# Graph attention: two tiles masked by one pass, in place, in a ring of eight tiles

### Which function is being tuned?

```python
# first layer (the last is the same with H = 8, then elu and a small MLP)
seq = (x @ W_seq).reshape(N, H, DH)
score1 = jnp.einsum('nhd,d->hn', seq, a1)
score2 = jnp.einsum('nhd,d->hn', seq, a2)
scores = leaky_relu(score1[:, :, None] + score2[:, None, :], 0.2)
scores = scores + (1.0 - adj)[None, :, :] * MASK_VAL
attn = softmax(scores, axis=-1)
hidden = jnp.einsum('hij,jhd->ihd', attn, seq).reshape(N, D)
```

### Which lines change?

`Wt` becomes a ring of eight tiles, and `Pt` is gone: VectorE masks two neighbouring tiles by one pass, in place in the ring. ScalarE now waits for the products that used its slot eight tiles earlier, and TensorE waits once per pair. VectorE's wait for the products is gone. To make room, the head results `hid` are written over the values `V`, and `cb` moves to the space that `V` had. In a head, ScalarE moves the sums of the head before after six ReLUs instead of four, and VectorE's `finish` comes after ten tiles instead of six.

```diff
--- before.py
+++ after.py
@@ -219,9 +219,9 @@
     W = core.take(KD * D, m.w).rearrange("p (k d) -> p k d", k=KD)
     a1, a2 = core.take(D), core.take(D)
     w12 = core.take(KD * 2 * H).rearrange("p (k h) -> p k h", k=KD)
-    V = core.take(T * D, m.big_c).rearrange("p (t d) -> p t d", t=T)
-    hid = core.take(T * D, m.big_b).rearrange("p (t d) -> p t d", t=T)
-    s_rows, c_rows = core.take(N, m.big_b), core.take(N)
+    V = core.take(T * D, m.big_b).rearrange("p (t d) -> p t d", t=T)
+    hid = V
+    s_rows, c_rows = core.take(N, m.big_c), core.take(N)
     hT = core.take(2 * KD * BANK).rearrange("p (u k n) -> p u k n", u=2, k=KD)
     X = core.take(T * D, m.ring).rearrange("p (t d) -> p t d", t=T)
     hs = core.take(2 * D).rearrange("p (u d) -> p u d", u=2)
@@ -231,9 +231,9 @@
     tops, rowtop, rowmax, parts = core.take(H), core.take(1), core.take(1), core.take(QUARTERS)
     recip = core.take(T)
     Vs = core.take(2 * T * (DH + Q)).rearrange("p (u t e) -> p u t e", u=2, t=T)
-    cb = core.take(2 * N, m.ring).rearrange("p (u n) -> p u n", u=2)
-    Wt = core.take(2 * N).rearrange("p (u n) -> p u n", u=2)
-    Pt = core.take(2 * N).rearrange("p (u n) -> p u n", u=2)
+    cb = core.take(2 * N, m.big_c).rearrange("p (u n) -> p u n", u=2)
+    SLOTS = 8
+    Wt = core.take(SLOTS * N).rearrange("p (s n) -> p s n", s=SLOTS)
     ns = core.take(nb * BANK, m.w).rearrange("p (b n) -> p b n", b=nb)
     sums = lambda par, b: core.bank(nb * par + b)
     spans = [slice(c * TC, (c + 1) * TC) for c in range(QUARTERS)]
@@ -300,7 +300,7 @@
             gather(1, 1)
             with pool.Fori(1, H // 2) as p:
                 for u in range(2):
-                    pool.wait_ge(mm_done, p * (2 * T) + (u * T - T + 2))
+                    pool.wait_ge(mm_done, p * (2 * T) + (u * T - T + SLOTS))
                     gather(p * 2 + u, u)
 
         @block.scalar
@@ -343,20 +343,20 @@
             def head(h, par, before):
                 act.wait_ge(c_in[par], (h - par) * 8 + 16)
 
-                def relu(jt, v):
-                    act.wait_ge(prob_done, h * T + (jt + 1))
+                def relu(jt):
+                    act.wait_ge(mm_done, h * T + (jt + 1))
                     g = G[:, jt, bass.ds(h, 1)]
-                    nc.scalar.activation(Wt[:, v], cb[:, par], ACT.Relu, bias=-1.0, scale=g).then_inc(relu_done, 1)
-
-                for jt in range(4):
-                    relu(jt, jt % 2)
+                    nc.scalar.activation(Wt[:, jt % SLOTS], cb[:, par], ACT.Relu, bias=-1.0, scale=g).then_inc(relu_done, 1)
+
+                for jt in range(SLOTS - 2):
+                    relu(jt)
                 if before:
                     move_sums(h - 1, 1 - par)
-                for jt in range(4, T):
-                    relu(jt, jt % 2)
+                for jt in range(SLOTS - 2, T):
+                    relu(jt)
 
             def move_sums(h, par):
-                act.wait_ge(mm_done, h * T + (T + 2))
+                act.wait_ge(mm_done, h * T + (T + SLOTS))
                 act.wait_ge(turned, h + 1)
                 for b in range(nb):
                     last = nc.scalar.activation(ns[:, b], sums(par, b), ACT.Copy)
@@ -439,7 +439,6 @@
             nc.vector.tensor_tensor(S[:, :, 0:H], S[:, :, H:2 * H], tops.unsqueeze(1).broadcast_to([P, T, H]),
                                     ALU.subtract).then_inc(diff_ready, 1)
 
-            dve.sem_inc(prob_done, 2)
             dve.sem_inc(fin_done, 2)
             dve.wait_ge(m.adj_loaded, 16 * T * m.adj_loads)
 
@@ -457,18 +456,18 @@
                 last.then_inc(fin_done, 1)
 
             def head(h, par, before):
-                def prob(jt, v):
-                    dve.wait_ge(relu_done, h * T + (jt + 1 + 2 * T))
-                    dve.wait_ge(mm_done, h * T + (jt + 1))
-                    nc.vector.scalar_tensor_tensor(Pt[:, v], Wt[:, v], 1.0, m.adj[:, jt], ALU.add, ALU.mult) \
+                def prob(jt):
+                    pair = Wt[:, jt % SLOTS:jt % SLOTS + 2, :]
+                    dve.wait_ge(relu_done, h * T + (jt + 2 + 2 * T))
+                    nc.vector.scalar_tensor_tensor(pair, pair, 1.0, m.adj[:, jt:jt + 2, :], ALU.add, ALU.mult) \
                         .then_inc(prob_done, 1)
 
-                for jt in range(6):
-                    prob(jt, jt % 2)
+                for jt in range(0, 10, 2):
+                    prob(jt)
                 if before:
                     finish(h - 1, 1 - par)
-                for jt in range(6, T):
-                    prob(jt, jt % 2)
+                for jt in range(10, T, 2):
+                    prob(jt)
 
             heads_in_pairs(dve, head)
             finish(H - 1, 1)
@@ -534,7 +533,7 @@
             pe.wait_ge(diff_ready, 1)
             pe.wait_ge(v_moved, T)
 
-            pe.sem_inc(mm_done, 2)
+            pe.sem_inc(mm_done, SLOTS)
             pe.sem_inc(turned, 1)
 
             def turn(h, par):
@@ -547,13 +546,14 @@
                 last.then_inc(turned, 1)
 
             def head(h, par, before):
-                def products(jt, v):
-                    pe.wait_ge(prob_done, h * T + (jt + 3))
+                def products(jt):
+                    if jt % 2 == 0:
+                        pe.wait_ge(prob_done, h * (T // 2) + (jt // 2 + 1))
 
                     for b in range(nb):
                         for i in range(IB):
                             last = nc.tensor.matmul(sums(par, b)[i * Q:(i + 1) * Q, :], Vs[:, par, jt, b * Q:(b + 1) * Q],
-                                                    Pt[:, v, i * BANK:(i + 1) * BANK], start=False, stop=False,
+                                                    Wt[:, jt % SLOTS, i * BANK:(i + 1) * BANK], start=False, stop=False,
                                                     skip_group_check=True)
                     last.then_inc(mm_done, 1)
 
@@ -564,7 +564,7 @@
                     nc.tensor.matmul(sums(par, b), m.zeros[:, 0:P], m.zeros[:, :], start=True, stop=False,
                                      skip_group_check=True)
                 for jt in range(T):
-                    products(jt, jt % 2)
+                    products(jt)
                     if before and jt == 3:
                         turn(h - 1, 1 - par)
                     if degree and not before:
```

### Where does the old version spend its time?

One profiled execution on the slowest core, in us unless ns is written; L12 is line 12 of the kernel. 1 busy time (PEld: TensorE's weight loads), 2 busy tenths in 40 slices (PEclk: granted clock), 3 DMA queues, 4 the chain that ended last, 5 costly groups with the idle time before them and its releaser, 6 DMA issues. The chain is left out here.

```text
span 3758.4 us, 39933 instructions
## 1 busy us (share of the span) xinstructions
PE 3242.3 (86%) x14945; PEld 1373.5 (37%) x15000; DVE 2755.3 (73%) x3658; ACT 2194.2 (58%) x2135; POOL 242.7 (6%) x184
## 2 busy tenths in 40 slices
PE   7788888796599999896699999859999998899978
PEld 3212121153244444442344444424444443322226
DVE  4799999875999999837999999644233334388864
ACT  2788888634788888615798988313111111377743
POOL 1011111021000000000000000020000000011100
PEclk9999999996799999996899999979999999999989
DMA  6100000021012111113011111030111112200011
GB/s 151 36 34 22 33 22 29 33 76 37 14 26 33 34 30 29 28 37 123 23 34 34 43 42 34 28 140 1 48 42 42 42 42 70 69 24 23 22 62 45
DMA packets 118867, 163.17 MB, mean 43 GB/s; under 512 B 38520, under 2 KB 72184, under 8 KB 113592
## 3 DMA queue, kind: packets, MB, share of 16 engines
q1 hardware_dynamic: 81104, 136.29, 10.6%
q0 software_dynamic: 37632, 25.17, 4.6%
HBM read 157.05 MB, written 29.56 MB: 50 GB/s over the span
## 5 line engine op out<-in xcount | busy, mean ns | idle before, releaser
L204 PE MATMUL banks<-arena 128*128 128x512 f32 (+6 forms) x4560 | 1641.9, 515 | 138.6 <-ACT arena L1205 57.4
L204 PEld LDWEIGHTS banks<-arena 128*128 128x128 f32 (+4 forms) x4560 | 750.0, 181 | 969.2 <-issue 794.3
L1190 ACT ACTIVATE arena<-arena 128x2048 uint8<-128x2048 f32 x472 | 940.0, 1999 | 85.6 <-DVE arena L1093 72.1
L463 DVE SCALAR_TENSOR_TENSOR arena<-arena 128x2048 f32<-128x2048 f32 x384 | 890.1, 2346 | 78.0 <-PE banks L555 48.4
L555 PE MATMUL banks<-arena 128*32 128x512 f32 x7168 | 832.1, 599 | 111.9 <-DVE arena L463 111.7
L349 ACT ACTIVATE arena<-arena 128x2048 f32<-128x2048 f32 x384 | 769.7, 2006 | 189.7 <-DVE arena L463 175.7
L1075 DVE SCALAR_TENSOR_TENSOR arena<-arena 128x2048 bf16<-128x2048 f32 x276 | 648.6, 2350 | 1.3
L555 PEld LDWEIGHTS banks<-arena 128*32 128x32 f32 x7168 | 196.0, 109 | 707.0 <-DVE arena L463 381.2
L967 PE MATMUL banks<-arena 128*128 128x512 bf16 (+1 forms) x1249 | 416.0, 485 | 2.8 <-issue 1.1
L967 PEld LDWEIGHTS banks<-arena 128*128 128x128 bf16 (+1 forms) x1280 | 173.8, 139 | 202.5 <-issue 123.9
L953 PE MATMUL banks<-arena 64*128 64x512 f32 x256 | 152.8, 749 | 81.3 <-ACT arena L1184 75.8
(11 more groups left out here) (165 smaller groups left out, 2065.4 us busy)
## 6 DMA issues: line engine op xcount, KB each, us to landing
arena<-adjT POOLq DMA_DIRECT2D x48, 512.0 KB, 14.1
arena<-c SPq DMA_DIRECT2D x24, 1024.0 KB, 4.7
arena<-adjT SPq DMA_DIRECT2D x16, 1024.0 KB, 6.2
arena<-adj SPq DMA_DIRECT2D x16, 1024.0 KB, 5.1
arena<-x SPq DMA_DIRECT2D x12, 1024.0 KB, 13.3
x<-arena SPq DMA_DIRECT2D x32, 256.0 KB, 2.0
y<-arena SPq DMA_DIRECT2D x32, 256.0 KB, 2.4
arena<-L_U SPq DMA_DIRECT2D x4, 1024.0 KB, 12.0
```

Source lines behind the costliest of these rows:

```text
L204: last = nc.tensor.matmul(out, lhsT, rhs, start=(n == 0), stop=(n == len(pairs) - 1))
L463: nc.vector.scalar_tensor_tensor(Pt[:, v], Wt[:, v], 1.0, m.adj[:, jt], ALU.add, ALU.mult) \
L1190: nc.scalar.activation(out[i % 2][:, :], Es[u][:, :], func, bias=tables[u][:, MINUS, h:h + 1], accum_out=total[u]).then_inc(acc_ready, 1)
```

### How long did it take before?

| | before |
|---|---|
| time, median of 3 runs | 3758.82 us |
| the profiled execution's own time | 3760.29 us |
| its span in the profile | 3758.4 us |
| TensorE matmul busy | 3242.3 us (86%) |
| VectorE busy | 2755.3 us (73%) |
| ScalarE busy | 2194.2 us (58%) |
| GpSimd busy | 242.7 us (6%) |
| mask passes (line 463) | 116.7 to about 739 us, and 3272 to about 3628 us |

### Faster or slower?

Change in run time: -0.64%.

The changed kernel takes 3735.77 us (median of 4 runs, 3733.55 to 3736.07) against 3759.19 us for the kernel before beside it: a ratio of 0.9936, 95% interval 0.9919 to 0.9953, or 23.4 us by the medians. The profiled executions span 3758.4 us before and 3731.7 us after, 26.7 us apart: the profiled one before took 1.1 us more than its median, the one after 2.2 us less.

What follows compares the result with a forecast made beforehand. The prediction took VectorE to bound the first attention and TensorE the second. It summed 3758.8 us, less 17 in the first, plus 3 in the second, to about 3745 us, range 3735 to 3756.

Steps and rivals of the forecast that it cites:

- merging: First attention: one pass of 4096 elements for two of 2048, eight pairs in about 15 heads, saves 16 to 19 us.
- the waits: First attention: the ring of eight removes most of VectorE's 5.1 us idle per 400, some 5 us over the attention.
- The first attention as bound by VectorE: First attention, 16 heads: mask pass busy 387.4 of 400 us, so one tile costs what VectorE needs for it.
- The pass's fixed part: VectorE's mask pass: fixed part about 0.2 us, partly overlapping the neighbouring pass, so 0.13 to 0.16 us saved per pair.
- The later start and the longer tail: First attention: first pass waits for two relus, 2 us more; two tiles of products follow the last pass, about 2 us.
- The second attention: Second attention, bound by TensorE: starts about 4 us later, regains perhaps 1 to 4 us of waits; 3 us in the sum.
- The way to end slower: Products in bursts lower TensorE's clock, or in-place masking costs VectorE 5% per element, 27 us: about 3772 us; slower 0.06.

### Why the prediction came out right, and for another reason than it gave

The main cause of the measured 23.4 us is that the change breaks the hand-over loops between engines that two buffers had tied together. It is only to a small part the work saved by merging: with single passes kept and four buffers on both sides, the kernel took 3723.33 us, 35 us less than before, and with the change's ring of eight kept and only the merging undone it took 3720.09 us, 15.7 us less than the changed kernel. By the figures in the points below, the buffers brought about 18 us in the first attention and 6 us in the second; merging brought about 9 us in the first and lost 3.5 us there and 4 us in the second by later starts and a longer tail. The sum, about 25.5 us, is close to the 26.3 us by which the two attentions got shorter in the profiled executions.

The forecast of 3745 us lay 9.2 us above the measured 3735.77 us, and the range, 3735 to 3756 us, held by 0.8 us. That it held was partly luck: merging was put at 16 to 19 us and brought 9, the waits were put at 5 us and a few more in the second attention and brought about 24, and the two errors point opposite ways. The sum also took the cautious end of both its parts, since its own terms give 17 to 20 us gained in the first attention and 0 to 3 us lost in the second.

- **The first attention as bound by VectorE.** The prediction read this from a VectorE that was busy 387 of 400 us. In truth it was bound by a loop: mask pass 2.29, hand-over 0.13, ReLU 2.01, hand-over 0.12 us, in all 4.55 us for the two tiles of two buffers, where VectorE alone needs 4.40. With four ReLU buffers, two masked buffers and single passes (3742.44 us), a head fell from 38.6 to 37.55 us, 1.05 us a head, about 15 us in the attention; with two ReLU and four masked buffers (3748.87 us) it stayed at 38.6. Both kernels have the change's places in memory for the head results and `cb`, so these are not what shortens the head.
- **The waits, put at 5 us.** This term was the mis-sized one. The idle time on record, 5.1 us in 400, understates the loss, because a pass that is not held back starts 0.08 us before the record of the pass ahead ends. What the buffers brought was about 15 us from the second head on (four ReLU buffers alone) and 3.3 us in the first head (four masked buffers alone), where VectorE could now run ahead of a TensorE that also computes the degrees.
- **The pass's fixed part, put at 0.13 to 0.16 us a pair.** Too large by a factor of two: two single passes need 4.404 us from start to start and a merged one 4.335, 0.07 us less, or 0.55 us a head and 9 us in all. The prediction derived it from the lengths of other passes' records, 2351 and 752 ns (the mask passes' own records do differ by 0.14 to 0.17 us a pair), and allowed too little for their overlap. The Trainium skill's page "VectorE: DVE Perf Modes", in its section on the fixed extra latency per instruction, puts the fixed term of a pass at about 150 cycles of 0.96 GHz, by estimate 156 ns. The trace's records agree with it, by the 0.14 to 0.17 us just named; the distance between starts shows that about half of it overlaps the neighbouring pass.
- **The later start and the longer tail, 2 us each.** These were right: the first mask pass starts at 118.51 instead of 116.72 us, and from the end of the last one to the division it is 6.03 instead of 4.31 us. They eat up 3.5 of the 9 us.
- **The second attention, put at about 3 us slower.** It became 2.3 us faster. The later first product was right (8.5 us after the first ReLU instead of 4.4), but the regained waits were 6 us and not 1 to 4: from first to last product 349.9 instead of 356.3 us. With single passes, two ReLU and four masked buffers the attention gained 7.6 us, since its first product comes no later than before.
- **The way to end slower.** Neither in-place masking nor bursts of products cost what was feared. A clean in-place pass of two tiles took 4.42 us, and so did one into a second buffer. TensorE's granted clock was 1.00, its upper level of 2.4 GHz, from 160 to 700 us and from 3300 to 3575 us, before and after.

What the prediction did not see is GpSimd. It is no large part of the 23.4 us, since before the change the gathers lengthened two passes of a head as well, to 3.15 and 2.70 us instead of 2.29. But it settles what merging is worth once there are enough buffers. Merging should save 0.55 us a head, yet, both in the ring of eight, a head is 37.00 us with merged passes and 36.68 us with single ones. With merged passes GpSimd's two gather instructions fall into two mask passes, which take 5.30 and 4.84 instead of 4.42 us; in a kernel that leaves out the gathers from the third head on, but for one element per partition, the head fell from 37.00 to 35.69 us, so they cost 1.31 us. With single passes in a row and enough buffers the gather lasts 12 to 21 us, until VectorE's division, and only one pass is lengthened, by 0.44 us. So the gathers take back 0.87 us a head of what merging saves, by the lengths of the passes; single passes without gathers were not run. The later starts and the longer tail come on top: on balance the merging cost the 15.7 us by which the kernel with single passes is faster. Of these, 7.0 us lie in the first attention (591.34 against 598.34) and 5.2 us in the second (356.49 against 361.68); the rest is not accounted for.

### What carries over to other kernels?

Two engines that pass two buffers back and forth form a loop whose period is both their times and both hand-overs; compare it with twice the longer time, and if it is near or above, add buffers before making the instructions longer. An engine that is 97% busy by its records may still lose time, here about 3%: compare the distance between starts in a stretch that nothing holds back with that in the stretch in question. Merging instructions saved only the part that did not overlap, here 0.07 us a pair, and the merged step starts its consumer one step later, at the head and at the tail of a stage.

### What did the runs show of the hardware that was not expected?

- A mask pass with both inputs in SBUF and a GpSimd gather get in each other's way. Among the kernels with single passes, who gave way went with the gaps: where passes followed each other without a gap, the gather's first instruction (1.07 us alone) lasted 11.86 or 20.66 us, to the next division; where a late start left a gap of 0.03 to 0.05 us, it got in at once or at the next pass and made that pass 3.03 to 3.16 us long instead of 2.29. Merged passes also overlapped by 0.08 us, yet there the gather got in at the first boundary (1.26 us) and made that pass 5.30 us long. Why merged passes let it in and single ones did not was not tried and stays open. They differ not in length alone: the gather was ready 0.33 us before the end of a merged pass, and, where it waited longest, 2.11 us before the end of a single one.
- The Trainium skill's page "SBUF — State Buffer", in the section "Who interferes with whom", says that a VectorE instruction with two SBUF inputs contends with a GpSimd instruction that reads SBUF; its section "SBUF: two separate sides" says that whichever of the two starts first keeps the shared ports for its whole instruction while the other is blocked. The trace agrees that they block each other, with the numbers above; but a gather that waits 20.66 us, through nine mask passes, waits for more than the one instruction ahead of it.
- A copy of one element per partition by GpSimd took 0.48 us beside the mask passes and lengthened none of them.
